# Attention and ternary feed-forward on one core: the weight load, the roundings and the turn units are moved

**Trace summary.** One profiled execution on the slowest core, in us unless ns is written; L12 is line 12 of the kernel. 1 busy time (PEld: TensorE's weight loads), 2 busy tenths in 40 slices (PEclk: granted clock), 3 DMA queues, 4 the chain that ended last, 5 costly groups with the idle time before them and its releaser, 6 DMA issues. The chain is left out here.

```text
span 1842.2 us, 30180 instructions
## 1 busy us (share of the span) xinstructions
PE 1662.9 (90%) x8524; PEld 1020.7 (55%) x8524; DVE 986.4 (54%) x1709; ACT 1008.7 (55%) x1965; POOL 604.9 (33%) x594
## 2 busy tenths in 40 slices
PE   2788988988998898998889879999999999999997
PEld 2333433433443343343344327888888888888886
DVE  1667767866876786696678734222323232323242
ACT  2376766776776676676677665333333333333332
POOL 2234324324433432442343122323333333323221
PEclk7699989988998998898899899999999999999999
DMA  4444344344334434433442233002020110101010
GB/s 139 116 137 132 96 120 146 90 127 136 111 111 132 137 93 133 140 105 111 138 131 82 74 124 115 23 1 69 2 68 29 39 46 23 46 23 46 0 46 23
DMA packets 108255, 159.34 MB, mean 86 GB/s; under 512 B 14576, under 2 KB 46064, under 8 KB 108176
## 3 DMA queue, kind: packets, MB, share of 16 engines
q1 hardware_dynamic: 108176, 158.49, 28.6%
HBM read 100.43 MB, written 56.69 MB: 85 GB/s over the span
## 5 line engine op out<-in xcount | busy, mean ns | idle before, releaser
L604 DVE TENSOR_REDUCE neg_max<-ring 128x1 f32<-128x512 f32 x1024 | 654.7, 683 | 299.0 <-PE ring L788 295.9
L508 ACT ACTIVATE probs<-ring 128x512 f32<-128x512 f32 x1024 | 554.9, 602 | 164.9 <-PE ring L761 161.9
L988 POOL TENSOR_TENSOR ssq<-ssq,sq 128x512 f32<-128x512 f32 x120 | 168.0, 1400 | 451.6 <-ACT sq L1036 451.6
L1064 DVE TENSOR_TENSOR h<-up_ps,silu 128x512 f32<-128x512 f32 x128 | 88.5, 691 | 412.6 <-PE up_ps L1133 341.7
L798 PE MATMUL av_ps<-probs,vx 128*32 128x512 f32 x2048 | 295.4, 651 | 0.8 <-ACT probs L508 0.8
L788 PE MATMUL ring<-qk_even 50*128 50x512 f32 x512 | 203.2, 477 | 41.1 <-DMA qk_even<-parts_d 32.1
L761 PE MATMUL ring<-qk_odd 52*128 52x512 f32 x512 | 179.4, 470 | 58.2 <-ACT probs L508 49.0
L761 PE MATMUL ring<-qk_even 52*128 52x512 f32 x512 | 190.1, 483 | 41.7 <-ACT probs L508 34.4
L1034 ACT ACTIVATE hh<-h 128x512 fp32r<-128x512 f32 x128 | 80.9, 632 | 255.1 <-DVE h L1064 255.1
L788 PE MATMUL ring<-qk_odd 50*128 50x512 f32 x512 | 209.9, 477 | 9.3 <-ACT probs L508 7.1
L406 POOL TENSOR_TENSOR parts<-qk_f,parts 128x512 fp32r<-128x512 f32 x64 | 82.3, 1285 | 405.3 <-ACT parts L482 405.2
(11 more groups left out here) (91 smaller groups left out, 2226.2 us busy)
## 6 DMA issues: line engine op xcount, KB each, us to landing
parts_d<-parts SPq DMA_DIRECT2D x128, 256.0 KB
qk_even<-parts_d SPq DMA_DIRECT2D x128, 128.0 KB
qk_odd<-parts_d SPq DMA_DIRECT2D x128, 128.0 KB
xs<-in_x_dram SPq DMA_DIRECT2D x16, 512.0 KB, 3.5
qk_even<-parts_d SPq DMA_DIRECT2D x128, 64.0 KB
wf<-in_L_ffn_w_gate_up_dram SPq DMA_DIRECT2D x32, 256.0 KB, 2.8
qk_odd<-parts_d SPq DMA_DIRECT2D x128, 64.0 KB
y_d<-y_s SPq DMA_DIRECT2D x16, 512.0 KB, 3.0
```

Source lines behind the costliest of these rows:

```text
L508: act.activation(probs[:, k, 2 * half + odd, :], bank[:, :], ACT.Exp).then_inc(exp_done, 1)
L604: dve.tensor_reduce(out=neg_max[:, par, c:c + 1], in_=bank[:, :], axis=AX.X, op=ALU.max, negate=True).then_inc(max_done, 1)
L988: pool.tensor_tensor(ssq[:, par, :], ssq[:, par, :], sq[:, f % 2, :], ALU.add).then_inc(ssq_done, 1)
L1064: dve.tensor_tensor(h[:, f % 2, :], up_ps[f % 2][:, :], silu[:, f % 2, :], ALU.mult).then_inc(h_done, 1)
```

**Starting point.**

- median of 3 runs: 1838.96 us (1834.06 to 1852.38)
- the profiled execution: 1844.02 us, its span 1842.2 us
- mean granted clock: 0.933
- busy in the span: PE / DVE / ACT / POOL: 1662.9 / 986.4 / 1008.7 / 604.9 us
- 604 to 672 us (attention), busy of 68 us: PE / DVE / ACT / POOL: 61.32 / 50.78 / 48.92 / 23.95 us, clock 0.92
- 1240 to 1842 us (feed-forward), busy of 602 us: PE: 590.75 us, clock 0.99

**Computes.**

```python
# x: (16, 256, 512); attention with 16 heads of 16, over 512 positions
Q, K, V = (proj(Wq), proj(Wk), proj(Wv))
att = einsum('bhqd,bhkd->bhqk', Q, K) / sqrt(Dh) + b[0]
att = att * m + (1.0 - m) * NEG_INF
y = einsum('bhqk,bhkd->bhqd', softmax(att), V)      # back to (16, 256, 512)
# ternary weights, in groups of 64
w = w_fp32.astype(bfloat16); scale = clip(mean(abs(w_g)), 1e-08, None)
w_hat = clip(round(w_g / scale), -1, 1) * scale;  wq = w + (w_hat - w)
gate, up = split(einsum('bsd,hd->bsh', y, wq_gate_up), 2)
h = silu(gate) * up
x = x + einsum('bsh,dh->bsd', rms_norm(h), wq_proj)
```

**Change tried.** The raw weights of the next batch are loaded after the maxima of group 2 and after the last cast of this batch, ahead of two loads of projections, where they were the last thing of a batch. The rounding of x and of the projections goes from ScalarE to GpSimd, which also makes the rests. Turns, casts, sums and comparisons stand at other units.

```diff
@@ -55,11 +55,11 @@
 
 
 RING = 7
-TURNS = {3: ("max", -1), 5: ("qk", 0), 7: ("qk", 1), 10: ("max", 0), 13: ("qk", 2), 15: ("qk", 3), 17: ("v",
-         0), 20: ("max", 1), 21: ("y", 0), 22: ("y", 1), 23: ("y", 2), 24: ("max", 2), 25: ("y", 3),
-         27: ("v", 1)}
+TURNS = {1: ("max", -1), 3: ("qk", 0), 5: ("qk", 1), 9: ("max", 0), 13: ("qk", 2), 15: ("qk", 3), 17:
+         ("max", 1), 19: ("y", 0), 21: ("y", 1), 23: ("v", 0), 24: ("max", 2), 25: ("y", 2), 26:
+         ("y", 3), 27: ("v", 1)}
 TURN_UNIT = {turn: unit for unit, turn in TURNS.items()}
-SKIP_AFTER = (5, 7, 13, 15, 17)
+SKIP_AFTER = (3, 5, 13, 15, 23)
 
 
 def ring_order():
@@ -221,9 +221,9 @@
 
 
 
-        CAST_AT = [4, 5, 6, 11, 12, 15, 16, 19, 25]
-        SUM_AT = [12, 16, 26]
-        COMPARE_AT = [17, 19, 30]
+        CAST_AT = [3, 4, 10, 12, 13, 14, 18, 20, 21]
+        SUM_AT = [12, 15, 24]
+        COMPARE_AT = [17, 22, 26]
 
 
 
@@ -356,6 +356,8 @@
                     load_gate_up(1, FT, 2 * FT - 2)
                 load_max(group + 2, par, 2)
                 if not last:
+                    wait(sp, w_cast, 3 * CHUNKS * (batch + 1), sp_passed)
+                    load_w(batch + 1)
                     load_qkx(batch + 1, 1 - par, 2)
                     load_qkx(batch + 1, 1 - par, 3)
                 if not first:
@@ -365,8 +367,6 @@
                 for c in range(2):
                     sp.dma_start(wgu_d.rearrange("(n c p) d -> n c p d", c=2, p=P)[batch, c], wq2[:, c, :]).then_inc(w_out, 16)
                 sp.dma_start(wp_d.rearrange("(n r) (q d) -> n (r q) d", n=NB, d=T)[batch], wq2[:, 2, :]).then_inc(w_out, 16)
-                if not last:
-                    load_w(batch + 1)
 
             body(0, 0, 0, True, False)
             with sp.Fori(0, (NB - 4) // 2) as n:
@@ -390,7 +390,10 @@
                                pattern=[[-1, P]], channel_multiplier=1).then_inc(ident_step, 1)
 
             def split_x(batch):
+                wait(pool, x_in, 16 * batch + 16, pool_passed)
+                wait(pool, v_ready, 2 * batch, pool_passed)
                 for k in range(CT):
+                    pool.tensor_copy(xh[:, k, :], xs[:, k, :]).then_inc(x_lead, 1)
                     wait(pool, x_lead, CT * batch + k + 1)
                     pool.tensor_tensor(xl[:, k, :], xs[:, k, :], xh[:, k, :], ALU.subtract).then_inc(x_split, 1)
 
@@ -398,10 +401,11 @@
                 slot = i % 2
                 tile = 4 * batch + i
                 if i < 2:
-                    wait(pool, q_copied, 2 * batch + i + 1)
+                    wait(pool, q_copied, 2 * batch + i + 1, pool_passed)
                 else:
-                    wait(pool, k_copied, 2 * batch + i - 1)
-                wait(pool, parts_out[slot], 64 * batch + 32 * (i // 2))
+                    wait(pool, k_copied, 2 * batch + i - 1, pool_passed)
+                wait(pool, parts_out[slot], 64 * batch + 32 * (i // 2), pool_passed)
+                pool.tensor_copy(parts[:, slot, 0, :], qk_f[:, slot, :]).then_inc(lead_done, 1)
                 wait(pool, lead_done, tile + 1)
                 pool.tensor_tensor(parts[:, slot, 1, :], qk_f[:, slot, :], parts[:, slot, 0, :], ALU.subtract).then_inc(qk_split, 1)
 
@@ -456,13 +460,6 @@
 
         @block.scalar
         def _(act):
-            def lead_x(batch):
-                wait(act, x_in, 16 * batch + 16)
-                wait(act, v_ready, 2 * batch)
-                for k in range(CT):
-                    act.activation(xh[:, k, :], xs[:, k, :], ACT.Copy).then_inc(x_lead, 1)
-
-            lead_x(0)
             for i in range(3):
                 act.wait_ge(wt_ready, i + 1)
                 act.activation(w_h[:, i, :, :], ring[4 + i][:, :].rearrange("p (k o) -> p k o", k=CT), ACT.Copy).then_inc(wt_lead, 1)
@@ -471,15 +468,6 @@
                 wait(act, qk_ready, 4 * batch + i + 1)
                 wait(act, qk_split, 4 * batch + i - 1)
                 act.activation(qk_f[:, i % 2, :], bank[:, :], ACT.Copy).then_inc(q_copied, 1)
-
-            def lead(batch, i):
-                tile = 4 * batch + i
-                if i < 2:
-                    wait(act, q_copied, 2 * batch + i + 1)
-                else:
-                    wait(act, k_copied, 2 * batch + i - 1)
-                wait(act, parts_out[i % 2], 64 * batch + 32 * (i // 2))
-                act.activation(parts[:, i % 2, 0, :], qk_f[:, i % 2, :], ACT.Copy).then_inc(lead_done, 1)
 
             def copy_v(batch, par, i, bank):
                 wait(act, v_ready, 2 * batch + i + 1)
@@ -487,10 +475,8 @@
                     act.activation(vx[:, par, 2 * i + k, :, 0:DH],
                                    bank[:, C * k:C * k + C].rearrange("p (h d) -> p h d", d=DH), ACT.Copy).then_inc(v_copied, 1)
 
-            for i in range(4):
-                if i < 2:
-                    copy_q(0, i, ring[i])
-                lead(0, i)
+            for i in range(2):
+                copy_q(0, i, ring[i])
             act.wait_ge(v_fill, 2)
             copy_v(0, 0, 0, ring[4])
             copy_v(0, 0, 1, ring[5])
@@ -532,11 +518,8 @@
                     if kind == "qk":
                         if i < 2:
                             copy_q(batch + 1, i, bank_of(kind, i))
-                        lead(batch + 1, i)
                     if kind == "v":
                         copy_v(batch + 1, 1 - par, i, bank_of(kind, i))
-                    if unit == 0 and ("qk", 0) in turns.values():
-                        lead_x(batch + 1)
                     if with_casts and unit in CAST_AT:
                         n = CAST_AT.index(unit)
                         cast_w(batch, n // 3, n % 3)
```

**After the run.** The edit saved 6.9% of the run time.

The changed kernel takes 1715.59 us (median of 4 runs, 1712.25 to 1721.61), against 1842.24 us for the kernel before in the same comparison: a ratio of 0.9314, 95% interval 0.9258 to 0.9369, or 126.7 us less. The span of the profiled execution is 1719.8 us, its mean granted clock 0.96.

What follows compares the result with a forecast made beforehand. Feed-forward was taken as bound by TensorE, and attention as keeping TensorE nearly always busy but for one hole a batch. Sum: 1839 - 128 (load) + 6 (start) + 8 (new waits) = 1725 us, between 1698 and 1762.

Steps and rivals of the forecast that it cites:

- the right hole: Each batch in attention: ScalarE's first cast waits 6.8 us for raw weights, holding up TensorE's weight loads 6.1 us.
- the load alone closes the hole: Raw weight load issued after its batch's last cast: the wait goes entirely, 8.5 us for each of 15 batches, 128 us.
- The units were booked as nothing: Attention stage: the forecast sum has no term for the new units of turns, casts, sums and comparisons.
- The roundings on GpSimd were booked as a cost: Six copies a batch, at most 1.29 us each, 7.7 us on GpSimd; ScalarE's relief not limiting; only the start pays.
- the 6 us forecast: At the kernel's start, where GpSimd's rounding chains are serial, about 6 us are lost.
- The clock term: After each batch's hole TensorE's next 4.9 us run at clock 0.50, 2.4 us lost, which the change wins back.
- The small new waits: Vector work of about 47 us in a batch of 56 causes new waits, half a microsecond a batch, 8 us.

**Why the prediction was right in its time, and where its sum was wrong.**

The prediction said 1725 us and the kernel takes 1715.6, 126.7 us less than before. It named the right hole and put its whole width down to one transfer, which was wrong; what it missed on the other side made up for it, and that the two nearly cancel is luck.

**The main cause.** The kernel before loses time at each batch boundary because one DMA queue issues its transfers one after the other. From the maxima of group 1 to the raw weights of the next batch stood 52 issues and 27.2 us, and ScalarE then waited 6.8 us for the weights at its first cast, with TensorE held up behind it. With nothing but that load moved forward the kernel took 1763.7 us, 78.4 us less; with nothing but that load moved back in the changed kernel it took 1790.2, 74.6 us more. So the load's place is worth some 75 us, three fifths of the gain, whichever way it is measured. Added to it in this order, the new units gave 32.6 us and the roundings on GpSimd 15.5.

**The step that failed: the load alone closes the hole.** The prediction booked 8.5 us a batch, 128 us in all, to the load: 6.1 us of hole and 2.4 us of clock. Alone it gave 5.2 us a batch. In 400 to 944 us TensorE's idle time went from 6.5 to 3.4 us a batch, 3.1 us instead of 6.1, and its busy time from 57.8 to 55.6 us, 2.2 us, near the forecast for the clock. So the hole was mis-sized, for two reasons. First, the 6.1 us are the waits of TensorE's weight loads, which run beside its matmuls; the matmuls' own wait for those exponentials in the kernel before was shorter, 5.2 us a batch:

```profile
PE ring L761 <- ACT probs L508: 44.1, 20, 7.2
```

Second, behind the load the same queue carried the row maxima of the last group, which TensorE needs at unit 8. With the weights out of the way TensorE came there sooner and waited up to 4.1 us for them, 15.8 us in 544 or 1.7 us a batch, where it had been 2.5 us in 544. The kernel before did not show that wait in full, since the longer one covered it. A wait ended last by one transfer says how much is to be won down to the next, not down to nothing.

**The units were booked as nothing and gave 32.6 us.** On top of the load, the new units took the kernel from 1763.7 to 1731.1 us. Exchanging two turns alone, so that the maxima of group 1 are made at unit 17 and the projection of values at unit 20, gave 19.5 of them and removed the wait for the maxima: the chain of issues on the serial queue starts three units earlier. The casts, sums and comparisons at their new units, without the new turns, made the kernel 22 us slower, so that part alone is not the reason. Where the other 13.1 us come from was not separated.

**The roundings on GpSimd were booked as a cost and gave 15.5 us.** With them the kernel with the load and the units went from 1731.1 to 1715.6 us. GpSimd's six copies of a batch were put at up to 1.29 us each, what GpSimd's subtraction takes; they take 0.61 us. The Trainium skill, "GPSIMD Engine Reference", section "Elementwise — side-by-side cycle accounting", puts the cost of its two-input operation down to both operands passing one read port. The trace agrees: 612 ns with one input and 1287 ns with two, over the same 128x512 elements. The start did grow, near the 6 us forecast: VectorE's first maximum begins at 52.8 us instead of 52.3, but ScalarE's first exponential at 83.3 us instead of 78.8, 4.5 us later. With the load and the units alone it begins at 80.3, so about 3 us of this belong to the roundings. What made more than up for it is ScalarE: this engine, which the prediction left out of the limit because its busy share is low, does hold TensorE up in single units: with its roundings still there, TensorE waited 6.5 us for exponentials and 5.0 us for a copy in 540 us, waits that are gone when GpSimd rounds. At the old units the same relief was worth 5.1 us, hardly clear of the spread of the runs: there TensorE still waited 18.4 us in 544 for the maxima, as with the load alone (18.3).

**The clock term was right in kind.** TensorE's work of one batch took 57.8 us at a mean granted clock of 0.92 and 54.1 us at 0.97 (the levels are 1.00, 2.4 GHz, and 0.50, 1.2 GHz, so a smaller part ran at the lower one), beside idle time that fell from 6.5 to 2.0 us. With the load alone the clock was 0.96, the busy time 55.6 us and the idle time 3.4 us (590 exponentials, 9.22 batches in 544 us). So a batch gained nearly twice the idle time that went; how much of the 3.7 us of busy time is the clock and how much denser issue was not separated.

**The small new waits, booked at 8 us, were smaller.** VectorE was busy 48.3 us a batch instead of 47.7, in a batch 8.2 us shorter, and TensorE's matmuls waited for its maxima 1.9 us in 544, 0.2 us a batch or some 3 us in 15.

**What to carry to other kernels.**

When a wait is traced to a transfer, look at what stands ahead of it on the queue that issues it, and at what stands behind: moving one load forward uncovers the next wait of the same queue. The Trainium skill, "DMA: Bandwidth & Descriptors", section "Issuing engines are not separate DMA queues", says that issuing from several engines saves only the time to issue, usually small beside the transfer. Here one issue took about 0.43 us, as for the store of y, while that store landed 3.0 us after its issue (median of eight); so a single issue is the smaller part here too. But 52 of them took 27.2 us of a batch of 64.4, so the order of issues and the event that starts their chain were worth 20 to 78 us; issuing from a second engine was not tried.

**What was not expected of the hardware.**

At the turn of the loop, every second batch, the engines stopped: in one case ScalarE 4.3 us and TensorE's weight loads 3.7 us with no releaser in the profile. TensorE's matmuls stood still for 3.2 us, which the profile puts down to ScalarE's exponentials, and behind it the granted clock fell from 1.00 to a mean of 0.73 and 0.70, between its two levels. The changed kernel in stretches of 3 us:

```profile
560.00:563.00 3.00, 0.14 (x1) 0.09 (x1) 0.72 (x2) 0.87 (x2) 0.00 (x0) 1.00 0.83 213
563.00:566.00 3.00, 2.87 (x15) 0.80 (x14) 1.29 (x2) 2.26 (x6) 0.73 (x2) 0.73 0.79 250
566.00:569.00 3.00, 3.00 (x13) 1.75 (x12) 1.29 (x2) 2.20 (x4) 0.00 (x0) 0.70 0.29 97
```

ScalarE's stops of the changed kernel end at 222.6, 335.3, 448.3, 562.1, 674.5 and 787.6 us, some 113 us apart, which is two batches and one pass of the loop. Counted by ScalarE's 64 exponentials, the batches of the changed kernel in the loop take 54.0 to 54.1 us without such a stop and 58.3 to 60.5 us with one. The stop does not come from GpSimd's roundings, as it stands without them too: in 400 to 944 us ScalarE is idle with no releaser four times, 15.0 us in all, when the load is moved and the two turns are exchanged, and four times, 15.8 us, with the load and all the new units. In the kernel before no such stop is listed by itself, but ScalarE's wait for the weights was long in one batch and short in the next (8.62 us before the cast at 447.34 us, 4.93 before that at 512.00, 8.65 before that at 577.23). By the count of batches the short ones open a pass of the loop; that a part of the stop lay in front of them there is a reading, not shown. In the changed kernel TensorE's waits at these stops make 11.3 of the 19.5 us that it stood idle in 544 us. The DMA engines were 83% busy in the first of these stretches; whether the stop comes from that, from fetching instructions or from something else was not tried and stays open.
